# An audio tower on one core: each attention tile's chain laid over two steps

## The chip, the cores and the metric

The kernel runs on one core of a Trainium2 chip. The metric is the device time of one execution in microseconds (us), as the median of several runs. The engines are PE (TensorE, with PEld for its weight loads), DVE (VectorE), ACT (ScalarE), POOL (GpSimd) and SP (SyncE, which here only issues transfers). Each engine works through its own list of instructions in order; semaphores join the lists.

## What is computed

The reference, cut to its core (B = 64 batches of 64 features and 256 time steps, pooled in windows of 8 to 32 rows each; D = 64; 16 query heads on one key head; 8 experts):

```
scores  = einsum('bwkf,of->bwko', windows(x), w) + b
h       = sum(windows(x) * softmax(scores, axis=window), axis=window)      # (64, 32, 64)

a       = layernorm(h)
q, k, v = a @ wq.T, split(a @ wkv.T)
q, k    = rmsnorm(rope(q)) * q_norm_w, rmsnorm(rope(k)) * k_norm_w
p       = softmax(where(causal, q @ k.T / 8, -1e30))
h       = h + concat_heads(p @ v) @ wo.T

t       = layernorm(h)
probs   = softmax(t @ router_w.T);  rw, re = top_k(probs, 2);  rw = rw / rw.sum()
h       = h + t + sum_e combine[e] * (gelu(t @ w1[e] + b1[e]) @ w2[e] + b2[e])
```

## The kernel before

The 64 batches are taken as four quarters (q = 0 to 3) of 16 batches, and each quarter as four attention tiles of 4 batches: tile n = 4q + T, 16 tiles in all. The pooling is done in two halves of 32 batches; the second half's pooling lies among the tiles of quarter 0.

**The chain of a tile.** `S(n)` on TensorE makes the scores in the PSUM region P0. `by_query(n)` on VectorE transposes them into SBUF (L965) and takes each row's maximum (L968). `scale(n)` on GpSimd subtracts the maxima (L420) and multiplies by the query's root-mean-square factor (L423), which `query_scales(q)` on VectorE made for the whole quarter. `exp_out(n)` on ScalarE is the exponential (L636). `sums(n)` on VectorE sums the rows (L973) and takes the reciprocal (L974). `normalise(n)` on GpSimd multiplies by it (L430). `by_key(n)` on VectorE transposes the probabilities (L982). `PV(n)` on TensorE applies them to the values (L1283), and `attended_out(n)` on ScalarE copies the result to SBUF (in the helper line L549, like every copy). The scaled rows lie in a ring of four buffers.

**What else a quarter has.** Beside the tiles of quarter q each engine prepares quarter r = q + 1: layer norm of the pooled rows (`ln1`, on VectorE, ending in L907), its transpose `xT` (L1194), `xs_hi`, `xs_lo` and `xs_by_batch` (the layer norm's result in two precision parts, on ScalarE, VectorE and ScalarE), keys and values `kv` (L1204), the query projections `A(r, 0..3)` (L1216) with `q_out`, the rotations `D(r, 0..3)` (L1252) with `qr_out`, eight squares of the queries (four on GpSimd, L437, four on ScalarE, L617), their sums `ss` (L1235) and the transpose `ssT`; for the keys `rope` on GpSimd (L451 to L454), `keys` on VectorE (norm and gain, L935 to L943), the transpose `KT` (L1224) and `keys_in`. The experts follow one and two quarters later (f = q - 1, g = q - 2): `OP(f)`, the output projection (L1295), `y_out`, `yT` (L1304), `ln2` (L991 to L998), `x2T`, `xs2_hi`, `xs2_lo`, the router `lg`, `router`, `gate_exp`, `top2`, the hidden layer `L1` with `gelu`, the gates `cb` (L1348) with `gate_hidden` (L1047), `L2`, `zT` and `finish`. The last quarter's experts run alone at the end.

Every inverse root (`ln1`, `ln2`, `keys`, `query_scales`) is the helper `rsqrt`: eight short VectorE steps in a chain (L803 to L811). In the pooling, `score(half)` makes the window scores (L1161), `pool_softmax_begin` and `pool_softmax_end` with `pool_exp` between them the weights, `wb(half, i)` (L1172) spreads the weights over the features into PSUM, `pool_sum(half, i)` on VectorE multiplies them with the input (L874) and sums the windows, for some i with GpSimd doing the sums (`window_sum`, L472 to L476), and `hT` transposes the pooled rows.

**What sets the order.** All of it is written by hand. TensorE follows the list that `pe_order()` makes; in it each product gets a PSUM region, P0 for scores, P1 and P2 in turn for large products, B4 and B5 in turn for small ones, and a product waits until the one before it in its region has been copied out. A table `FILLERS` puts matmuls on zeros in front of some products. The other engines follow the loops over q at the end of their blocks. Where the text below speaks of rows r it means the rows of quarter r.

## Time and profile before

| | us |
|---|---|
| timed runs | 280.91, 281.78, 281.83 (median 281.78) |
| the profiled execution | 283.46 |
| its span, first to last instruction | 281.7 |
| busy in the span: PE, DVE, ACT, POOL | 209.1 (74%), 181.5 (64%), 114.4 (41%), 93.8 (33%) |
| mean granted TensorE clock | 0.82 of full speed |

A busy share is a mean over stages that have different limits, so it is read by stage; a row below gives, for a stretch of time, how long each engine was busy. The chain that ended last is spread thinly: PE 37%, DVE 33%, 13% with no wait that the profile shows, POOL 9%, ACT 3% of the span, and no line of the program above 7%. Rows of the timeline give the start in us, the duration in us, the engine, the line and operation, and in brackets the idle time of the engine just before and what ended it.

### The profile page before, as it was taken

How to read it: one execution, taken by the hardware profiler on the slowest of the kernel's cores; microseconds unless marked ns; L12 is line 12 of the kernel's file. 1: busy time of each engine (PE TensorE's matmuls, PEld its weight loads, DVE VectorE, ACT ScalarE, POOL GpSimd, SP SyncE). 2: the span in 40 equal slices, each digit the busy share in tenths (PEclk: the TensorE clock that was granted, in tenths of full speed). 3: DMA queues.
4: the chain of work that ended last, by engine and by line, in shares of the span. 5: the costliest groups of instructions: out<-in, count | busy, mean ns of one | idle time of the engine just before them, and what ended most of it. 6: DMA issues, size and time to landing. Idle time of an engine off the chain costs nothing.

```text
span 281.7 us, 4590 instructions
## 1 busy us (share of the span) xinstructions
PE 209.1 (74%) x1762; PEld 134.1 (48%) x1762; DVE 181.5 (64%) x427; ACT 114.4 (41%) x162; POOL 93.8 (33%) x106
## 2 busy tenths in 40 slices
PE   7599899758625934998793688888699377594765
PEld 3256468645415911565671265576256134152632
DVE  1068789495396139497887858898772958435452
ACT  2011294436630532377537344863741222610350
POOL 0003455056754271273561215357220344100000
PEclk9799999968965885699979599999859855779557
DMA  4799800000000000000000000000000000000000
GB/s 143 242 235 389 196 0 3 0 2 0 1 0 2 0 3 0 2 0 1 2 2 0 0 2 0 21 1 2 0 2 1 0 21 0 0 3 0 19 0 19
DMA packets 7317, 9.28 MB, mean 33 GB/s; under 512 B 1920, under 2 KB 6656, under 8 KB 7168
## 3 DMA queue, kind: packets, MB, share of 16 engines
q1 hardware_dynamic: 6464, 7.81, 9.2%
q10 hardware_dynamic: 832, 1.19, 1.6%
q8 instruction: 14, 0.23, 0.3%
q14 instruction: 7, 0.06, 0.1%
HBM read 8.47 MB, written 0.52 MB: 32 GB/s over the span
## 4 chain that ended last, share of the span: by engine, by line
PE 37%; DVE 33%; issue 13%; POOL 9%; ACT 3%; DMA 3%; SPq 1%; DVEq 0%; POOLq 0%; ACTq 0%
PE ps_P L1295 7%; PE ps_P L1252 6%; POOL sq_sb L430 4%; PE ps_B L1148 3%; PE ps_P L1283 3%; DMA x_sb<-x 3%; PE ps_B L1363 3%; PE ps_B L1161 3%; PE ps_P L1348 2%; DVE sq_sb L965 2%; DVE prod L874 2%; DVE ktmp L893 2%; DVE row_stat L973 2%; POOL sq_sb L420 1%; POOL sq_sb L437 1%
## 5 line engine op out<-in xcount | busy, mean ns | idle before, releaser
L549 ACT ACTIVATE q_sb<-ps_P 128x1024 f32<-128x1024 f32 x32 | 32.4, 1026 | 24.4 <-PE ps_P L1283 20.0
L1252 PE MATMUL ps_P<-q_sb,rot_sb 128*128 128x128 f32 x256 | 35.6, 300 | 8.4 <-DVE prod L874 8.2
L1252 PEld LDWEIGHTS ps_P<-q_sb,rot_sb 128*128 128x128 f32 x256 | 33.3, 212 | 13.0 <-issue 13.0
L420 POOL TENSOR_TENSOR sq_sb<-sq_sb,row_stat 128x512 f32<-128x512 f32 x16 | 16.8, 1047 | 62.1 <-DVE row_stat L968 62.0
L430 POOL TENSOR_TENSOR sq_sb<-sq_sb,row_stat 128x512 f32<-128x512 f32 x16 | 16.8, 1050 | 45.5 <-DVE row_stat L974 45.5
L1283 PE MATMUL ps_P<-probT,x_sb 64*128 64x512 f32 x64 | 23.8, 826 | 10.2 <-issue 7.3
L549 ACT ACTIVATE qr_sb<-ps_P 128x1024 f32<-128x1024 f32 x16 | 16.3, 1021 | 24.7 <-PE ps_P L1252 24.7
L982 DVE STREAM_TRANSPOSE probT<-sq_sb 128x512 f32<-128x512 f32 x16 | 11.4, 711 | 19.4 <-POOL sq_sb L430 19.4
L1295 PE MATMUL ps_P<-q_sb,woT 64*64 64x256 f32 x256 | 20.1, 479 | 2.1 <-ACT q_sb L549 1.1
L1216 PE MATMUL ps_P<-xs,wqT 128*128 128x512 f32 x64 | 19.0, 429 | 1.6 <-DVE prod L874 0.6
L965 DVE STREAM_TRANSPOSE sq_sb<-ps_P 128x512 f32<-128x512 f32 x16 | 11.1, 693 | 13.5 <-PE ps_P L1272 13.5
L423 POOL TENSOR_TENSOR sq_sb<-sq_sb,rq 128x512 f32<-128x512 f32 x16 | 17.2, 1074 | 7.1 <-DVE rq L811 6.0
L549 ACT ACTIVATE xs<-ps_B 128x512 fp32r<-128x512 f32 x8 | 6.6, 820 | 30.7 <-PE ps_B L1194 18.4
L973 DVE TENSOR_REDUCE row_stat<-sq_sb 128x16 f32<-128x512 f32 x16 | 10.9, 683 | 12.3 <-ACT sq_sb L636 12.2
L1295 PEld LDWEIGHTS ps_P<-q_sb,woT 64*64 64x64 f32 x256 | 12.5, 174 | 11.2 <-issue 6.7
L1148 PE MATMUL ps_B<-zeros 128*64 128x256 f32 x58 | 15.1, 415 | 1.5 <-POOL zeros L485 1.2
L1216 PEld LDWEIGHTS ps_P<-xs,wqT 128*128 128x128 f32 x64 | 11.5, 197 | 8.1 <-ACT q_sb L549 4.0
L1047 DVE TENSOR_TENSOR x_sb<-ps_P,x_sb 128x1024 f32<-128x1024 f32 x8 | 9.6, 1221 | 7.2 <-PE ps_P L1348 7.2
L1283 PEld LDWEIGHTS ps_P<-probT,x_sb 64*128 64x128 f32 x64 | 6.2, 231 | 15.0 <-issue 11.1
L1194 PE MATMUL ps_B<-cst,ln_sb 128*128 128x128 f32 x16 | 3.5, 358 | 12.7 <-DVE x_sb L953 6.7
L549 ACT ACTIVATE x_sb<-ps_B 128x256 f32<-128x256 f32 (+1 forms) x12 | 5.4, 452 | 18.1 <-PE ps_B L1363 11.2
L1338 PE MATMUL ps_P<-xs,w1s 128*128 128x512 f32 x32 | 12.2, 529 | 0.0
(151 smaller groups left out, 411.7 us busy)
## 6 DMA issues: line engine op xcount, KB each, us to landing
x_sb<-x SPq DMA_DIRECT2D x4, 512.0 KB, 8.2
x_sb<-x SPq DMA_DIRECT2D x2, 1024.0 KB, 11.8
rot_sb<-rot SPq DMA_DIRECT2D x1, 2048.0 KB, 11.7
cst<-const ACTq DMA_DIRECT2D x1, 565.0 KB, 4.0
qr_sb<-wq_t ACTq DMA_DIRECT2D x2, 256.0 KB, 6.4
woT<-wo_t SPq DMA_DIRECT2D x2, 256.0 KB, 10.9
out<-prod SPq DMA_DIRECT2D x4, 128.0 KB, 1.9
qr_sb<-w_t SPq DMA_DIRECT2D x2, 128.0 KB, 11.1
```

The lines of the kernel that those rows point to most:

```text
L420: link(nc.gpsimd.tensor_tensor(r, r, row_stat[:, n % PROB_RING, 0, :].unsqueeze(2).to_broadcast([P, H, W]), ALU.subtract))
L423: nc.gpsimd.tensor_tensor(r, r, rq[:, n, :].unsqueeze(2).to_broadcast([P, H, W]), ALU.mult).then_inc(S["logits_ready"], 1)
L430: nc.gpsimd.tensor_tensor(r, r, row_stat[:, n % PROB_RING, 2, :].unsqueeze(2).to_broadcast([P, H, W]), ALU.mult).then_inc(S["prob_ready"], 1)
L549: return nc.scalar.activation(o, i, ACT.Copy)
L965: nc.vector.transpose(prob[:, n % PROB_RING, :, :].rearrange("p (g a) s -> p g (a s)", g=2), t[:, :].rearrange("p (g n) -> p g n", g=2)[:, ...
L973: link(red(row_stat[:, n % PROB_RING, 1, :], tile_rows(n), AX, ALU.add))
L1148: mm(o[0:64, 0:256], zeros[:, 0:64], zeros[:, :], start=True, stop=True)
L1216: ins = mm(o[:, 512 * a:512 * a + 512], wqT[:, part, P * p:P * p + P], xs[:, q % 2, :], start=part == 0, stop=part == 1)
L1252: i = mm(o[:, P * t:P * t + P], rot_sb[:, 8 * k + t, :], q_sb[:, q % 2, 8 * k + t, :, :].rearrange("p a b -> p (a b)"), start=True, stop=True)
L1283: i = mm(o[:, 512 * s:512 * s + 512], values_sb[r, q % 2, T, :], probT[r, n % 2, :], start=True, stop=True)
L1295: i = mm(o[64 * h2:64 * h2 + 64, 512 * bb:512 * bb + 256], woT[r, h, :], o_sb[r, q % 2, h, :], start=a == 0, stop=a == NPAIR - 1)
L1338: ins = mm(o[:, TOK * c:TOK * c + TOK], w1s[:, part, P * pr:P * pr + P], xs[:, (s + 1) % 2, :], start=part == 0, stop=part == 1)
```

## The change

- **Two steps for a tile's chain.** On VectorE `by_key(n)` moves behind `by_query(n + 1)`. On TensorE `S(n + 1)` moves ahead: in front of the second half of the gates and `OP`, and `S(n + 2)`, `S(n + 3)` right behind `PV(n)`, `PV(n + 1)`; the next quarter's first scores are made at the end of the quarter. `query_scales(r)` is done at the end of quarter q instead of behind the first maxima of quarter r; only `query_scales(0)` stays behind `by_query(0)`, where before it stood ahead of it.
- **One chain of roots.** For quarters 1 and 2 `keys(q)` also makes the layer norm of the rows of quarter q + 1; both variances go through one `rsqrt` on 8 columns. `ln1(2)` and `ln1(3)` are gone. (`ln1(1)` stands alone, behind `keys(0)`.)
- **Squares.** For quarters 1 to 3 all eight squares are ScalarE's; GpSimd keeps four for quarter 0.
- **Pooling.** `score(1)` moves in front of `xT(0)`, where eight of eleven filler matmuls go; `pool_softmax_begin(1)` and `pool_exp(1)` move forward. `pool_sum(1, i)`, `window_sum(1, 3)` and `wb(1, i)` shift by about a step.
- At the front ScalarE copies the keys and values before most query projections, and GpSimd does `rope(0)` after one square instead of two.

The diff, cut (the loops of VectorE and TensorE in the order that the listings below show):

```diff
-FILLERS = {("score", 0): 6, ("wb", 0, 0): 8, ("hT", 0): 10, ("xT", 0): 11, ("wb", 0, 3): 1, ("A", 0, 0): 1,
+FILLERS = {("score", 0): 6, ("wb", 0, 0): 8, ("hT", 0): 10, ("xT", 0): 3, ("wb", 0, 3): 1, ("A", 0, 0): 1,
...
     add3("wb", 0, 2)
-    add1("xT", 0)
+    add("B5", "score", 1)
+    add("B4", "xT", 0)
...
             def keys(q):
+                w = NT if q == 0 or q == 3 else 2 * NT
+                ss, v, y, tmp = (stat[:, i, 0:w] for i in range(1, 5))
+                if w > NT:
+                    wait_freed(dve, "hT", q + 1)
+                    deviations(h_sb[:, NT * (q + 1):NT * (q + 2), :], NT)
+                    dev, sqd = ktmp[:, 0, :, :], ktmp[:, 1, :, :]
+                    link(tt(sqd, dev, dev, ALU.mult))
+                    red(stat[:, 1, NT:w], sqd, AX, ALU.add)
                 dve.wait_ge(S["keys_rotated"], q + 1)
...
+                link(rsqrt(y, v, tmp))
...
             for q in range(Q):
                 by_query(n)
-                if q:
-                    query_scales(q)
+                if q == 0:
+                    query_scales(0)
+                    pool_sum(1, 0)
+                else:
+                    by_key(n - 1)
                 if r < Q:
                     xs_lo(r)
...
                 sums(n + 3)
-                by_key(n + 3)
-                if r + 1 < Q:
-                    ln1(r + 1)
+                if r < Q:
+                    query_scales(r)
+            by_key(NTILES - 1)
```

On ScalarE, from the second query projection of a quarter on:

```diff
-                if r < Q:
-                    q_out(r, 1)
-                exp_out(n + 1)
-                if r < Q:
+                    q_out(r, 1)
                     q_out(r, 2)
                     q_out(r, 3)
+                    for p in range(3):
+                        q_square(r, p)
...
                 if f >= 0:
                     xs2_hi(f)
                 if r < Q:
-                    q_square(r, 1)
                     q_square(r, 3)
                     qr_out(r, 0)
                 attended_out(n + 1)
                 if r < Q:
+                    q_square(r, 4)
                     q_square(r, 5)
-                    q_square(r, 7)
                 exp_out(n + 2)
```

On GpSimd, in each quarter:

```diff
                 scale(n + 2)
-                if r < Q:
-                    squares(r, 0)
-                    squares(r, 2)
+                if q == 0:
+                    window_sum(1, 3)
                 normalise(n + 2)
-                if r < Q:
-                    squares(r, 4)
-                    squares(r, 6)
```

In the listings below the lines of after are those of the changed file, 2 to 12 off: `by_query` is L965, L968 before and L977, L980 after; `sums` L973, L974 and L985, L986; `by_key` L982 and L994.

**VectorE, quarter 1, from the sums of tile 5 on.** Before:

```order
L973 TENSOR_REDUCE row_stat<-sq_sb 128x16
L974 RECIPROCAL row_stat<-row_stat 128x16
L982 STREAM_TRANSPOSE probT<-sq_sb 128x512
L965 STREAM_TRANSPOSE sq_sb<-ps_P0 128x512
L968 TENSOR_REDUCE row_stat<-sq_sb 128x16
L1004 TENSOR_TENSOR xs<-ps_B4,xs 64x512
L935 TENSOR_REDUCE stat<-key_tmp 128x4
L936 TENSOR_SCALAR stat<-stat 128x4
L803 TENSOR_SCALAR stat<-stat 128x4
```

The same place in the changed kernel:

```order
L985 TENSOR_REDUCE row_stat<-sq_sb 128x16
L986 RECIPROCAL row_stat<-row_stat 128x16
L977 STREAM_TRANSPOSE sq_sb<-ps_P0 128x512
L980 TENSOR_REDUCE row_stat<-sq_sb 128x16
L994 STREAM_TRANSPOSE probT<-sq_sb 128x512
L1016 TENSOR_TENSOR xs<-ps_B4,xs 64x512
L885 TENSOR_REDUCE stat<-h_sb 128x4
L886 SCALAR_TENSOR_TENSOR ktmp<-stat,h_sb 128x256
L937 TENSOR_TENSOR ktmp<-ktmp 128x256
L938 TENSOR_REDUCE stat<-ktmp 128x4
L940 TENSOR_REDUCE stat<-key_tmp 128x4
L942 TENSOR_SCALAR stat<-stat 128x4
```

The transpose of tile 5's probabilities has moved behind tile 6's scores and maxima, and the first four steps of the layer norm of quarter 3's rows stand ahead of the keys' own sum.

**TensorE, quarter 0, around the scores of tile 3** (`L1267` and `L1272` before, `L1279` and `L1284` after; `L1252` and `L1264` are the rotations). Before:

```order
L1172 MATMUL ps_P2<-pool_ws,row_sel 128x256 x4
L1283 MATMUL ps_P1<-probT,x_sb 128x512 x2
L1252 MATMUL ps_P2<-q_sb,rot_sb 128x128 x8
L1252 MATMUL ps_P1<-q_sb,rot_sb 128x128 x8
L1224 MATMUL ps_B5<-cst,kn 128x128 x4
L1267 MATMUL ps_P0<-onehot_bf,mask_bf 32x256 x8
L1272 MATMUL ps_P0<-qr_sb,x_sb 32x256 x8
```

In the changed kernel:

```order
L1184 MATMUL ps_P1<-pool_ws,row_sel 128x256 x4
L1198 MATMUL ps_B4<-cst,pooledT 128x128 x2
L1264 MATMUL ps_P2<-q_sb,rot_sb 128x128 x8
L1295 MATMUL ps_P1<-probT,x_sb 128x512 x2
L1279 MATMUL ps_P0<-onehot_bf,mask_bf 32x256 x8
L1284 MATMUL ps_P0<-qr_sb,x_sb 32x256 x8
L1264 MATMUL ps_P2<-q_sb,rot_sb 128x128 x8
L1264 MATMUL ps_P1<-q_sb,rot_sb 128x128 x8
```

Tile 3's scores now follow `PV(1)` directly, ahead of two rotations and the keys' transpose.

**GpSimd, quarter 1, tiles 6 and 7.** Before:

```order
L420 TENSOR_TENSOR sq_sb<-sq_sb,row_stat 128x512
L423 TENSOR_TENSOR sq_sb<-sq_sb,rq 128x512
L437 TENSOR_TENSOR sq_sb<-q_sb 128x512 x2
L430 TENSOR_TENSOR sq_sb<-sq_sb,row_stat 128x512
L437 TENSOR_TENSOR x_sb<-q_sb 128x512 x2
```

In the changed kernel:

```order
L422 TENSOR_TENSOR sq_sb<-sq_sb,row_stat 128x512
L425 TENSOR_TENSOR sq_sb<-sq_sb,rq 128x512
L432 TENSOR_TENSOR sq_sb<-sq_sb,row_stat 128x512
L422 TENSOR_TENSOR sq_sb<-sq_sb,row_stat 128x512
L425 TENSOR_TENSOR sq_sb<-sq_sb,rq 128x512
```

The four squares between and behind tile 6's rows are gone from GpSimd.

## Rows read from the trace of the kernel before

**Rows 1.** Busy us (and instructions) by stage: PE, PEld, DVE, ACT, POOL; clock, DMA.

```profile
0.00:65.35 65.35, 53.84 (x392) 35.55 (x393) 40.80 (x87) 22.19 (x35) 18.54 (x27) 0.92 0.45 131
65.35:108.70 43.35, 23.95 (x244) 17.56 (x243) 23.13 (x46) 16.10 (x22) 22.73 (x25) 0.78 0.00 1
108.70:155.53 46.83, 36.94 (x369) 24.75 (x369) 37.52 (x96) 25.91 (x36) 20.00 (x21) 0.86 0.00 1
155.53:201.58 46.05, 38.31 (x395) 25.21 (x395) 36.44 (x85) 25.15 (x35) 19.82 (x21) 0.94 0.01 4
201.58:243.69 42.11, 28.99 (x210) 15.28 (x210) 28.57 (x72) 14.07 (x20) 12.68 (x12) 0.67 0.01 4
243.69:281.70 38.01, 27.05 (x154) 15.77 (x154) 15.04 (x46) 11.01 (x17) 0.00 (x0) 0.68 0.02 8
```

**Rows 2.** Waits of VectorE, 65.35 to 108.70: us in total, times, longest.

```profile
DVE row_stat L973 <- ACT sq_sb L636: 7.9, 2, 5.0
DVE probT L982 <- POOL sq_sb L430: 7.3, 4, 4.1
DVE sq_sb L965 <- PE ps_P L1272: 4.8, 1, 4.8
```

**Rows 3.** Timeline, from tile 6's normalised rows to tile 7's first scaling step.

```profile
140.04 1.05 POOL L430 TENSOR_TENSOR sq_sb<-sq_sb,row_stat 128x512 f32<-128x512 f32 x1 [3.15 <-DVE row_stat L974]
...
141.05 2.04 POOL L437 TENSOR_TENSOR x_sb<-q_sb 128x512 f32<-128x512 f32 x2
141.12 0.71 DVE L982 STREAM_TRANSPOSE probT<-sq_sb 128x512 f32<-128x512 f32 x1 [0.71 <-POOL sq_sb L430]
141.76 0.67 DVE L965 STREAM_TRANSPOSE sq_sb<-ps_P 128x512 f32<-128x512 f32 x1
142.47 0.69 DVE L968 TENSOR_REDUCE row_stat<-sq_sb 128x16 f32<-128x512 f32 x1
...
143.24 1.05 POOL L420 TENSOR_TENSOR sq_sb<-sq_sb,row_stat 128x512 f32<-128x512 f32 x1 [0.15 <-DVE row_stat L968]
```

**Rows 4.** Groups of ScalarE's instructions: exponentials and squares; busy us, mean ns.

```profile
L636 ACT ACTIVATE sq_sb<-sq_sb 128x512 f32<-128x512 f32 x16 | 10.0, 625 | 2.7 <-POOL sq_sb L423 2.5
...
L617 ACT ACTIVATE sq_sb<-q_sb 128x512 f32<-128x512 f32 x10 | 5.8, 637 | 0.0
```

**Rows 5.** Timeline, three steps of the keys' root in quarter 1.

```profile
134.96 0.96 DVE L804 TENSOR_TENSOR stat<-stat 128x4 f32<-128x4 f32 x1
...
135.96 0.96 DVE L805 TENSOR_TENSOR stat<-stat 128x4 f32<-128x4 f32 x1
136.95 0.16 DVE L806 SCALAR_TENSOR_TENSOR stat<-stat 128x4 f32<-128x4 f32 x1
```

**Rows 6.** Timeline, start of quarter 1: TensorE after a gap, PV(3), attended_out(3).

```profile
108.93 1.08 PE L1194 MATMUL ps_B<-cst,ln_sb 128*128 128x128 f32 x4 [6.05 <-DVE ln_sb L907]
...
109.95 2.08 PE L1283 MATMUL ps_P<-probT,x_sb 64*128 64x512 f32 x4
...
112.07 1.02 ACT L549 ACTIVATE q_sb<-ps_P 128x1024 f32<-128x1024 f32 x1 [0.98 <-PE ps_P L1283]
```

**Rows 7.** Timeline, layer norm of quarter 2's rows: first step, root's start, last step.

```profile
104.53 0.38 DVE L887 TENSOR_REDUCE stat<-h_sb 128x4 f32<-128x256 f32 x1
...
106.31 0.17 DVE L899 TENSOR_SCALAR stat<-stat 128x4 f32<-128x4 f32 x1
...
108.10 0.69 DVE L907 TENSOR_TENSOR ln_sb<-ktmp,stat 128x512 f32<-128x512 f32 x1
```

**Rows 8.** Stages as in rows 1, cut to OP(0) and OP(1).

```profile
113.15:118.73 5.58, 5.58 (x73) 3.26 (x81) 2.70 (x4) 1.59 (x2) 2.10 (x2) 0.66 0.02 3
162.90:166.58 3.68, 3.68 (x66) 2.80 (x68) 2.08 (x4) 1.35 (x2) 1.05 (x1) 1.00 0.02 4
```

**Rows 9.** Timeline, tile 0: transposed scores, row sums.

```profile
57.63 0.70 DVE L965 STREAM_TRANSPOSE sq_sb<-ps_P 128x512 f32<-128x512 f32 x1
...
62.54 0.68 DVE L973 TENSOR_REDUCE row_stat<-sq_sb 128x16 f32<-128x512 f32 x1
```

**Rows 10.** Waits of GpSimd in the whole span, for the query roots.

```profile
POOL sq_sb L423 <- DVE rq L811: 6.0, 3, 2.0
```

More of the change, by code:

```diff
@@ L152, in pe_order @@
             add2("cb", g, 0)
+        add("P0", "S", n + 1)
+        if g >= 0:
             add2("cb", g, 1)
@@ L496, in _ @@
             squares(0, 0)
+            rope(0)
             squares(0, 2)
-            rope(0)
             squares(0, 4)
@@ L698, in _ @@
             copy(routerT[:, 0, :], router_raw).then_inc(S["weights_hi"], 1)
+            xs_by_batch(0)
             q_out(0, 0)
+            kv_out(0)
+            q_out(0, 1)
             h_out(1)
-            xs_by_batch(0)
-            q_out(0, 1)
             q_out(0, 2)
-            kv_out(0)
             q_out(0, 3)
@@ L710, in _ @@
             q_square(0, 7)
-            for k in range(1, 3):
-                qr_out(0, k)
+            qr_out(0, 1)
+            qr_out(0, 2)
             ssq_out(0)
+            keys_in(0)
             qr_out(0, 3)
-            keys_in(0)
-            pool_exp(1)
             for q in range(Q):
@@ L756, in _ @@
                     qr_out(r, 1)
+                    q_square(r, 6)
+                    q_square(r, 7)
                     qr_out(r, 2)
@@ L931, in keys @@
             def keys(q):
[L933 to L939 removed]
+                w = NT if q == 0 or q == 3 else 2 * NT
[6 more added lines that the diff above has]
+                    red(stat[:, 1, NT:w], sqd, AX, ALU.add)
+                dve.wait_ge(S["keys_rotated"], q + 1)
+                link(red(stat[:, 1, 0:NT], key_tmp[:, :, :], AX, ALU.add))
+                if w > NT:
+                    ts(stat[:, 2, NT:w], stat[:, 1, NT:w], 1.0 / D, EPS_LN, ALU.mult, ALU.add)
+                link(ts(stat[:, 2, 0:NT], stat[:, 1, 0:NT], 1.0 / D, EPS_RMS, ALU.mult, ALU.add))
+                link(rsqrt(y, v, tmp))
+                a = ktmp[:, 1, :, :]
+                link(tt(a, k_sb[:, :, :], bc(stat[:, 3, 0:NT], D), ALU.mult))
                 if q:
@@ L1081, in _ @@
                 if q == 0:
-                    pool_sum(1, 0)
+                    pool_sum(1, 1)
                 sums(n)
@@ L1085, in _ @@
                     expert_selectors()
+                by_query(n + 1)
                 by_key(n)
-                by_query(n + 1)
+                if q == 0:
+                    pool_sum(1, 2)
                 if f >= 0:
                     ln2(f)
-                if q == 0:
-                    pool_sum(1, 1)
                 sums(n + 1)
@@ L1095, in _ @@
                     finish(g)
+                if q == 0:
+                    pool_sum(1, 3)
+                by_query(n + 2)
                 by_key(n + 1)
-                if q == 0:
-                    pool_sum(1, 2)
-                by_query(n + 2)
                 if f >= 0:
@@ L1104, in _ @@
                     keys(r)
-                if q == 0:
-                    pool_sum(1, 3)
                 sums(n + 2)
```

70 lines of the change are left out of this document (34 added, 36 removed).

## The prediction

> **What bounds the kernel now.** I read the stage table first [rows 1]. I cut it where VectorE starts the row maxima of attention tile 1, 4, 8 and 12, where the last probability transpose ends, and at the end. No engine is full in any stage: between 65.35 and 243.69 us VectorE is the busiest or nearly so, with 23.13 of 43.35 us, 37.52 of 46.83, 36.44 of 46.05 and 28.57 of 42.11. So the middle is bound by a chain that hops between engines, and what it costs is VectorE's own work plus VectorE's waits. The waits come next: in the first stage 7.9 us for ScalarE's exponentials, 7.3 for GpSimd's normalised rows, 4.8 for TensorE's scores, 20.0 together [rows 2]; that is the whole idle time of the stage. Then one tile change in time [rows 3]: GpSimd normalises tile 6 (140.04, 1.05 us), VectorE has nothing to do until it can transpose it (141.12), only then turns to tile 7's scores (141.76 and 142.47), and only then GpSimd can subtract tile 7's maxima (143.24). While GpSimd normalises, VectorE idles; while VectorE does its three steps, GpSimd has nothing of the tile chain. That is what the change overlaps.
>
> **The new step.** In the changed order VectorE does tile n+1's transpose and maxima (0.67 + 0.69) while GpSimd normalises tile n (1.05), and tile n's second transpose (0.71) while GpSimd scales tile n+1. Taken alone, a step loses the wait of about 1.1 us and the 0.7 us that now lies beside GpSimd: 1.8 us, 27 us over 15 steps. It does not get that much, because ScalarE's order holds exp(n+1) behind attended_out(n), which needs PV(n), which needs the transpose that now comes later: 0.71 for the transpose, up to 2.08 for PV (half of it at the full clock), 1.02 for attended_out and 0.63 for the exponential [rows 3, 4, 6], 3.4 to 4.4 us after the normalise, against two scalings of 1.05 and the exponential, 2.7. So I sum by stage, VectorE's work and its waits apart.
>
> **Head, to 65.35.** The second half's pooling scores come some 10 us earlier on TensorE, in the place of eight of the eleven filler matmuls, so TensorE's way from the first query projections to the rotations loses them; the fillers' going costs nothing, since real matmuls stand where they kept the engine busy. The layer norm of rows 1 moves behind the keys, and the query roots behind the first row maxima. Followed instruction by instruction, that brings the first transpose from 57.63 [rows 9] to about 53.6, 4 us. Then most of it is given back: the query roots (about 3 us, GpSimd's subtract of 1.05 and the 2.0 that it waits for them in a later quarter [rows 3, 10]) and the first pooling product with its sum now stand ahead of xs_lo(1) on VectorE; ScalarE's xs_by_batch(1) waits for that, and exp(0) is queued behind xs_by_batch. I get sums(0) about 1 us later than its 62.54 [rows 9], and, since nothing then stands between it and tile 1's maxima, tile 1 at 64.9 instead of 65.35. **Term: -0.5** (between -4, if exp(0) is not held, and +2).
>
> **Quarter 0, 43.35 us.** Of the 20.0 us of waits [rows 2]: the 4.8 for the scores goes, as S(3) is now in front of D(1,1) to D(1,3), KT and the squares' sums. The 7.3 for GpSimd goes: three waits of 1.1 are filled by the next tile's maxima, and the one of 4.1 (window_sum and rope ahead of normalise(1)) turns into a wait of 2.5 for wb(1,3), which stands on TensorE behind A(1,1) to A(1,3) and which pool_sum(1,3), now ahead of tile 2's maxima, needs. Of the 7.9 for exponentials the first (2.9) shrinks to 1.5, exp(1) still being behind attended_out(0); the second (5.0) becomes 3.0: exp(3) behind attended_out(2) behind PV(2) behind the late transpose. New waits 2.5 + 1.5 + 3.0 = 7.0. The work stays about level: the layer norm of rows 2 (104.53 to 108.8, 4.3 us) goes, and 2.5 of it, all but the root from 106.31 to 108.10, returns inside the keys' chain [rows 7]; the query roots of quarter 1 (2.7) come in; and 1 to 2 of stalls go, since GpSimd no longer squares. **Term: -13** (between -7 and -17: half of the waits returning, or most of the 7 going too).
>
> **Quarter 1, 46.83.** Work: the layer norm of rows 3 saves 4.3 - 2.5 = 1.8. The keys' chain is full of stalls: its 4-element steps take 0.96 while GpSimd squares and 0.16 once it has stopped [rows 5]; three such stalls are 2.4 us, and GpSimd's squares go to ScalarE. Query roots no longer beside a subtract: -0.4. In all -4.5 by the chain. Waits: the four on GpSimd of about 1.1 go, but exp(4) now is behind PV(3) (2.08), attended_out(3) and xs_by_batch(2) (1.02 each, taking one for the other) and its own 0.63: after the second transpose 4.8 us, of which xs_lo hides 0.9, so 3.9 stay. The layer norm after attention waits 2.6 for OP (5.58 [rows 8]), y_out and yT, and 0.8 for xs2_hi behind three squares on ScalarE. 7.3 in place of 6.7 (9.3 of idle time less the short gaps of 96 instructions [rows 1]). **Term: -3.9** (-8 to 0).
>
> **Quarter 2, 46.05.** Work -3.4: the stalls of keys(3), of the query roots and of the layer norm after attention, which no longer runs beside a scaling; the same chain through PV(7), cb, OP, L2 and yT ends the wait before the layer norm, and xs2_hi behind three squares costs up to 1.9. Waits 8.2 in place of 7.3, counted as above. **Term: -2.4** (-6 to +1).
>
> **Quarter 3, 42.11.** The query roots are gone from here (-3.1); the waits grow from 11.6 to 13.3, as cb now is behind PV(11), which needs the late transpose (+4), while those on GpSimd shrink by 2.4. **Term: -1.4** (-5 to +2). The 38.0 us behind the last transpose are the same instructions: **0**.
>
> **ScalarE and the squares.** Twelve squares come to ScalarE at 0.64 [rows 4], 2.5 us in each of quarters 0 to 2, on an engine with 16.1 to 25.9 us busy in a stage [rows 1]. What they push is named above (two squares ahead of exp, 1.3; three ahead of xs2_hi, 1.9); the rest lies while ScalarE waits for rotations. If that cover is gone they cost 3 x 2.5 = 7.5.
>
> **Does the new overlap collide?** During the two GpSimd squares at 141.05 the transposes took 0.71 and 0.67 and the maxima 0.69 [rows 3], as alone: they don't. The keys' small steps do [rows 5], and the doubled keys(1) now runs beside scale(2) and window_sum(1,3); I leave it 2 us of such stalls in quarter 0's term.
>
> The Trainium skill, SBUF — State Buffer, "Who interferes with whom", says that a VectorE instruction with two SBUF inputs contends with a GpSimd instruction that reads SBUF, and that the one that comes second is blocked until the other ends. By that rule every two-input step of keys(1) that starts beside those five GpSimd instructions waits one out: an estimate of 4 us in place of 2, and the sum would be 264. The rows show such stalls in three steps of a chain of eight, not in all [rows 5], so I keep 2.
>
> **Sum.** -0.5 - 13 - 3.9 - 2.4 - 1.4 = -21.2: span 281.7 to 260.5. The profiled execution was 283.46, 1.76 outside its span, so 262.3; the median of the timed runs is 281.78, 1.7 below it, which would give 260.6. What I have not seen costs more often than it gives, so I take **262.0**.
>
> **Rivals.**
> *The waits come back* (20%). Every engine works in order, and following the new order by hand I found few waits for regions of PSUM; one overlooked makes everything behind it late. If the exponential is late by one more microsecond on each of 8 steps and the squares lose their cover (some 3), the time is about 273. For it: rows 2 show that ScalarE was the largest wait already. Against it: S(3) needs no such luck.
> *The added wait outweighs* (4%, slower). On VectorE tile n's second transpose is now queued behind the wait for S(n+1). Where S(n+1) is late, PV(n), attended_out(n) and exp(n+1) are late with it; before, only tile n+1 was. The scores were waited for four times, 4.8 us in quarter 0 [rows 2]. If each of 15 steps lost 1.6 us that way, 24 us, all is given back: about 285. It decides from 1.4 us a step. Against it: S(n+1) now stands right behind PV(n-1) or A(r,0), and needs only a region freed two steps earlier.
> *A faster TensorE* (15%). OP(0) took 5.58 us at a mean granted clock of 0.66 of full speed, so mostly at 1.2 GHz and then at 2.4, not long after TensorE had stood still for 6.05 us; OP(1) took 3.68 at 1.00, all at 2.4 GHz [rows 6, 8]. With shorter gaps more of it runs at the high level: one or two OPs of 1.9, a PV of 1.0 and a quarter of the some 36 us of waits that I left (7.0 + 7.3 + 8.2 + 13.3) are 12: 250. The stages with most idle time have 0.78 and 0.67, the fullest 0.94 [rows 1]. The Trainium skill, TensorE: Matmul & The Clock Gate, "What's actually happening", has the gate closed by default and opened by activity; by that a denser order is paid twice, and the rows agree so far.
> *The order gives nothing* (1%): the steps are bound as before and only the stalls go, about 280.
>
> **How the numbers follow.** The forecast's own range is 256 to 268, with 60%. The range adds two thirds of the waits' rival (13%) and half of the faster one (8%): 253 to 274. About 0.5% is what a measurement of this kernel can tell from no change: faster 0.95, same 0.01, slower 0.04.
>
> **What would show it.** Right: tile 4's row maxima start near 95 instead of 108.7, tile 8's near 138, tile 12's near 182; the wait for scores in quarter 0 is gone; small steps of the keys take 0.16 to 0.2; GpSimd's wait for the query roots (3 times, 2.0) is gone [rows 10]; exp(4) ends its step's wait. Wrong: the transposes or maxima beside GpSimd take over 0.8; VectorE waits over 1.4 us for scores in most steps; xs2_hi or exp is late by several squares.

## The result, and the profile after

The changed kernel took 248.79 us (three runs, 248.78 to 249.74), the kernel before 281.78: a ratio of 0.885, 95% interval 0.881 to 0.889. That is 33.0 us less, where 19.8 were forecast, and 4.2 below the low end of the range. The profiled execution is one of the runs: 248.79 us, span 247.0, mean granted clock 0.90 (0.82 before).

Medians below leave out the two executions that count as slow, one of `two_alone` (270.00 us) and one of the kernel before beside `s_alone` (283.35).

The stages of the trace after, cut at the same events as in [rows 1] (the transpose of the scores just ahead of the row maxima of tile 1, 4, 8 and 12, the end of the last probability transpose, the end); columns as there, so the last three are the granted clock, the DMA share and GB/s:

```profile
0.00:62.12 62.12, 47.86 (x373) 31.66 (x374) 41.45 (x87) 21.38 (x31) 17.40 (x27) 0.97 0.47 137
62.12:91.00 28.88, 23.16 (x251) 16.84 (x250) 21.59 (x46) 20.31 (x30) 20.05 (x22) 0.96 0.01 1
91.00:131.71 40.71, 34.28 (x369) 23.00 (x369) 31.91 (x88) 25.47 (x38) 15.79 (x17) 0.92 0.01 2
131.71:174.79 43.08, 37.61 (x391) 24.62 (x391) 32.77 (x85) 28.25 (x42) 16.05 (x17) 0.92 0.01 5
174.79:212.23 37.44, 24.56 (x210) 12.65 (x210) 24.73 (x64) 13.66 (x20) 12.63 (x12) 0.77 0.01 4
212.23:247.00 34.77, 23.10 (x154) 14.36 (x154) 15.01 (x46) 10.94 (x17) 0.00 (x0) 0.80 0.02 8
```

Against [rows 1]: quarter 0 lost a third. In quarters 1 and 2 it is VectorE's own work that shrank (37.52 to 31.91, 36.44 to 32.77). And the last row has as many instructions on every engine as before, yet takes 34.77 us in place of 38.01, at a clock of 0.80 in place of 0.68. Together the stages shrank by 34.7 us, not 33.0, as the traced execution of before was 1.7 above its median.

VectorE's longest waits after (us in total, times, longest), of the whole span:

```profile
DVE prod L1003 <- PE ps_B L1316: 14.0, 4, 5.9
DVE x_sb L1059 <- PE ps_P L1360: 11.3, 6, 3.2
DVE row_stat L985 <- ACT sq_sb L632: 11.1, 6, 3.7
...
DVE probT L994 <- POOL sq_sb L432: 1.2, 1, 1.2
```

The wait for GpSimd's normalised rows came to 19.4 us over the whole span before (ahead of L982); it is one piece of 1.2 now. What is left waits for TensorE's results, in the first three rows directly or through ScalarE. The chain that ended last says it too; the shares of the span, after:

```profile
PE 59%; DVE 16%; issue 10%; ACT 9%; DMA 4%; SPq 1%; DVEq 0%; ACTq 0%
```

TensorE had 37% of it before, VectorE 33%, GpSimd 9%. GpSimd is gone, and TensorE is now what most of the chain runs through.

### The profile page after: what moved, and what is told of

Its sections match the earlier page's. It is cut to its first block, busy times and chain, and to the rows that moved or that the text cites. A ratio compares the mean times of both kernels' runs of the same rounds, so it can differ in the third digit from the quotient of the medians.

```text
span 247.0 us, 4540 instructions
## 1 busy us (share of the span) xinstructions
PE 190.6 (77%) x1746; PEld 123.1 (50%) x1746; DVE 167.4 (68%) x411; ACT 120.0 (49%) x174; POOL 81.9 (33%) x94
## 4 chain that ended last, share of the span: by engine, by line
PE 59%; DVE 16%; issue 10%; ACT 9%; DMA 4%; SPq 1%; DVEq 0%; ACTq 0%
PE ps_P L1264 12%; PE ps_P L1295 7%; PE ps_P L1307 6%; PE ps_P L1228 4%; DMA x_sb<-x 4%; ACT q_sb L545 3%; PE ps_B L1375 3%; PE ps_B L1247 3%; PE ps_P L1284 3%; PE ps_B L1160 3%; PE ps_P L1360 2%; PE ps_B L1332 2%; PE ps_B L1173 2%; PE ps_B L1316 2%; ACT x_sb L677 2%
## 5 line engine op out<-in xcount | busy, mean ns | idle before, releaser
L1295 PE MATMUL ps_P<-probT,x_sb 64*128 64x512 f32 x64 | 22.5, 783 | 22.6 <-issue 22.2
L1264 PE MATMUL ps_P<-q_sb,rot_sb 128*128 128x128 f32 x256 | 31.0, 278 | 3.1 <-ACT q_sb L545 3.1
L1264 PEld LDWEIGHTS ps_P<-q_sb,rot_sb 128*128 128x128 f32 x256 | 29.3, 192 | 5.4 <-issue 5.4
L985 DVE TENSOR_REDUCE row_stat<-sq_sb 128x16 f32<-128x512 f32 x16 | 10.9, 682 | 11.2 <-ACT sq_sb L632 11.1
L1307 PE MATMUL ps_P<-q_sb,woT 64*64 64x256 f32 x256 | 16.0, 403 | 0.2 <-ACT q_sb L545 0.2
L1160 PE MATMUL ps_B<-zeros 128*64 128x256 f32 x42 | 12.7, 458 | 1.7 <-POOL zeros L487 1.2
L1307 PEld LDWEIGHTS ps_P<-q_sb,woT 64*64 64x64 f32 x256 | 10.3, 144 | 6.4 <-issue 1.9
L872 DVE TENSOR_TENSOR prod<-ps_P,x_sb 128x1024 f32<-128x1024 f32 x8 | 9.8, 1222 | 3.8 <-PE ps_P L1184 3.7
L994 DVE STREAM_TRANSPOSE probT<-sq_sb 128x512 f32<-128x512 f32 x16 | 11.2, 702 | 1.2 <-POOL sq_sb L432 1.2
L977 DVE STREAM_TRANSPOSE sq_sb<-ps_P 128x512 f32<-128x512 f32 x16 | 11.1, 695 | 0.8 <-PE ps_P L1284 0.8
L1284 PE MATMUL ps_P<-qr_sb,x_sb 64*32 64x256 f32 x256 | 11.6, 435 | 0.0
```

What stands on the lines that cost most here:

```text
L977: nc.vector.transpose(prob[:, n % PROB_RING, :, :].rearrange("p (g a) s -> p g (a s)", g=2), t[:, :].rearrange("p (g n) -> p g n", g=2)[:, ...
L994: nc.vector.transpose(probT[:, n % 2, :], flat_rows(n)).then_inc(S["prob_moved"], 1)
L1160: mm(o[0:64, 0:256], zeros[:, 0:64], zeros[:, :], start=True, stop=True)
L1264: i = mm(o[:, P * t:P * t + P], rot_sb[:, 8 * k + t, :], q_sb[:, q % 2, 8 * k + t, :, :].rearrange("p a b -> p (a b)"), start=True, stop=True)
L1284: i = mm(o[W * j4:W * j4 + W, 512 * h2:512 * h2 + 256], keys_sb[r, b, :], qr_sb[r, b, :, :].rearrange("p a t -> p (a t)"), start=False, st ...
L1295: i = mm(o[:, 512 * s:512 * s + 512], values_sb[r, q % 2, T, :], probT[r, n % 2, :], start=True, stop=True)
```

## Experiments: what each part is worth

Times are medians; the runs of before beside them had medians of 280.9 to 281.9 us. Stage rows and waits are of one traced execution each.

**One step again (`one_step`).** In each of the four tiles:

```diff
-                by_query(n + 1)
-                by_key(n)
+                by_key(n)
+                by_query(n + 1)
```

> The changed kernel with one thing undone: on VectorE tile n's second transpose stands again ahead of tile n+1's first transpose and maxima; roots, squares, pooling, the score order on TensorE and the place of the query roots stay as changed. Theory (the two-step order is the main part): each of 15 steps again waits about 1.1 us for the normalised rows, and the 0.7 us transpose again lies in the row, while the exponentials come up to 1.5 us earlier: some 0.5 to 1.2 us a step, 8 to 18 in all, 257 to 267 us. Rival (the pieces around it are the gain, the order is even): 247 to 252 us.

258.01 us: 9.2 back, inside the theory's range, at its low end. The profiled execution was its fastest, 255.59, 6.8 above the changed kernel's; 1.9 of that lie in the tail, which the next section comes to. Its stages, quarters 0 to 3:

```profile
63.89:95.83 31.94, 21.78 (x246) 15.52 (x245) 22.20 (x46) 19.51 (x27) 19.05 (x21) 0.93 0.01 1
95.83:137.93 42.10, 33.44 (x369) 22.48 (x369) 34.32 (x88) 26.18 (x39) 16.29 (x17) 0.95 0.01 2
137.93:180.57 42.64, 37.47 (x391) 24.58 (x391) 33.94 (x86) 29.29 (x44) 16.13 (x17) 0.94 0.01 5
180.57:217.13 36.56, 24.89 (x210) 12.92 (x210) 24.95 (x63) 12.22 (x18) 12.65 (x12) 0.77 0.01 4
```

1.8 us are lost in the head, 3.1 and 1.4 in quarters 0 and 1; quarters 2 and 3 are 0.4 and 0.9 shorter than with two steps. Waits are only part of the loss: VectorE's busy time is 173.0 us in place of 167.4, for the same 411 instructions. In quarters 2 and 3, if my reading of the chain holds, the late transpose, PV and attended_out cost as much as the overlap gives.

**The order alone (`two_alone`), the scores alone (`s_alone`).** The kernel before with both lists reordered, and with TensorE's list alone; the edit to VectorE's list is the one above, reversed. TensorE's, cut:

```diff
         add2("PV", n)
+        add("P0", "S", n + 2)
...
         add2("PV", n + 1)
+        add("P0", "S", n + 3)
...
             add1("ssT", r)
+            add("P0", "S", n + 4)
```

> The kernel before with the two-step order alone: VectorE's by_key(n) behind by_query(n + 1), and S(n + 1) on TensorE where the changed kernel has it; squares, roots, query roots and pooling as before. Theory A (the parts add up; undone in the changed kernel the order cost about 9 us): 270 to 274 us. Theory B (with GpSimd's squares behind normalise(n + 2), TensorE's sum of squares, and with it PV(n + 2) and the exponential of tile n + 3, wait for GpSimd, so the order alone gains little): 276 to 282 us.

> The kernel before with the scores alone moved ahead: S(n + 1) on TensorE where the changed kernel has it, VectorE's order as before. It splits the 13 us that the two-step order alone gave. Theory A (most of that is the wait for scores, 4.8 us in quarter 0, 13.5 in all): 272 to 276 us. Theory B (most of it is VectorE's own order, the transpose and maxima beside GpSimd's normalise): 278 to 282 us.

267.67 us for both, 14.2 below its before; 274.16 for the scores alone, 7.1 below. Theory A of both runs holds, and the first goes past it. But the scores did not pay where I looked: quarter 0 of `s_alone` took 42.64 (43.35 before), its wait of 4.8 us for S(3) [rows 2] replaced by a longer one for the exponentials (12.1 in place of 7.9). They paid in quarter 3. Stages of `s_alone`, quarters 0 and 3:

```profile
64.37:107.01 42.64, 23.92 (x244) 17.66 (x243) 23.03 (x46) 15.98 (x22) 22.74 (x25) 0.82 0.00 1
...
198.03:235.49 37.46, 23.85 (x210) 12.81 (x210) 27.50 (x72) 14.29 (x21) 12.62 (x12) 0.82 0.01 5
```

42.11 became 37.46. There, in the trace of before, VectorE waited 5.4 us in one piece for the scores of tile 13, queued on TensorE behind both halves of the gates and OP(2) (waits, 201.58 to 243.69):

```profile
DVE sq_sb L965 <- PE ps_P L1272: 5.4, 1, 5.4
DVE probT L982 <- POOL sq_sb L430: 5.1, 5, 1.2
```

Not all of these gains are the order's own. The tail, whose instructions neither edit touches, took 34.74 us in the trace of `two_alone` (clock 0.79) and 35.41 in that of `s_alone` (0.74), in place of 38.01 (0.68), and quarter 3 of `s_alone` ran at 0.82 in place of 0.67: part is TensorE's clock.

**Squares back on GpSimd (`squares_back`), squares alone (`squares_alone`), the sum of squares behind PV (`squares_back_ss`).**

```diff
+                if r < Q:
+                    squares(r, 0)
+                    squares(r, 2)
                 normalise(n + 2)
+                if r < Q:
+                    squares(r, 4)
+                    squares(r, 6)
```

ScalarE's list loses these four. The second moves them the other way in the kernel before. The third has the edit shown, and in TensorE's list `add1("ss", r)` behind `add2("PV", n + 2)` instead of in front.

> The changed kernel with the squares of quarters 1 to 3 as before, four on GpSimd and four on ScalarE. Theory (GpSimd's squares stall VectorE's small steps): the keys' steps take 0.96 again in three places a quarter, 2 to 2.5 us in each of three quarters on VectorE, less what ScalarE gains by 2.5 us of squares fewer: 251 to 256 us, VectorE's busy time 5 us up. Rival (VectorE's lower busy time has another cause; ScalarE's squares cost as much as they save): 247 to 250 us.

> The kernel before with the squares alone moved: all eight of quarters 1 to 3 on ScalarE, in the changed kernel's places. Theory A (the squares' 11.8 us are their own: no stalls of VectorE's small steps, and no 2 us in GpSimd's row between a tile's normalise and the next subtract): 269 to 273 us. Theory B (they are worth that only with the two-step order, since with one step GpSimd has time to spare): 275 to 281 us.

> The changed kernel with four squares a quarter back on GpSimd, which cost 11.8 us, and TensorE's sum of squares moved from in front of PV(n + 2) to behind it. Theory A (most of the 11.8 is a queue: the sum waits for GpSimd's last squares, PV(n + 2) stands behind it, and with it the exponential of tile n + 3, for which VectorE then waited 7.4 us in quarter 0 in place of 2.8): 252 to 257 us. Theory B (it is GpSimd's 2 us between two tiles and VectorE's stalled small steps): 258 to 262 us.

260.58, 277.86 and 257.48 us. Put back into the changed kernel the squares cost 11.8 us, more than my range; moved alone in the kernel before they give 4.0 (ratio 0.986, interval 0.983 to 0.990), which is Theory B there. The trace of `squares_back`, quarter 0, shows both ways in which they cost:

```profile
80.32 2.03 POOL L439 TENSOR_TENSOR sq_sb<-q_sb 128x512 f32<-128x512 f32 x2
80.42 0.96 DVE L807 SCALAR_TENSOR_TENSOR stat<-stat 128x8 f32<-128x8 f32 x1
...
81.42 0.96 DVE L808 SCALAR_TENSOR_TENSOR stat<-stat 128x8 f32<-128x8 f32 x1
...
86.74 2.04 POOL L439 TENSOR_TENSOR x_sb<-q_sb 128x512 f32<-128x512 f32 x2
...
88.73 1.05 POOL L422 TENSOR_TENSOR sq_sb<-sq_sb,row_stat 128x512 f32<-128x512 f32 x1
88.87 1.93 PE L1250 MATMUL ps_B<-sq_sb,cst 128*32 128x128 f32 x32 [4.00 <-issue]
...
92.16 1.13 PE L1298 MATMUL ps_P<-probT,x_sb 64*128 64x512 f32 x4
...
94.91 0.69 DVE L988 TENSOR_REDUCE row_stat<-sq_sb 128x16 f32<-128x512 f32 x1 [7.35 <-ACT sq_sb L638]
```

The two steps of 0.96 are stalls like those of [rows 5]; VectorE's busy time in the span is 173.85 us in place of 167.45, 6.4 more. And at 86.74 GpSimd squares while tile 3's maxima have been ready since about 86.9; it subtracts them at 88.73. TensorE's sum of squares starts behind the squares, at 88.87 after 4.0 us of standing still, PV(2) behind the sum, tile 3's exponential behind that, and VectorE waits 7.35 us. The same row in the changed kernel's own trace:

```profile
87.12 0.69 DVE L985 TENSOR_REDUCE row_stat<-sq_sb 128x16 f32<-128x512 f32 x1 [2.84 <-ACT sq_sb L632]
```

Moving the sum behind PV gives back 3.1 of the 11.8, and 257.48 lies between the ranges of the two theories. But the edit does not take the queue away. ScalarE copies the sum's result, and in its list that copy still stands ahead of attended_out(2). In the trace of `squares_back_ss`:

```profile
87.45 1.55 PE L1299 MATMUL ps_P<-probT,x_sb 64*128 64x512 f32 x4 [2.79 <-issue]
...
92.16 0.39 ACT L552 ACTIVATE ssq_sb<-ps_B 128x128 f32<-128x128 f32 x1 [6.86 <-PE ps_B L1251]
92.34 1.06 ACT L552 ACTIVATE q_sb<-ps_P 128x1024 f32<-128x1024 f32 x1
...
93.94 0.69 DVE L989 TENSOR_REDUCE row_stat<-sq_sb 128x16 f32<-128x512 f32 x1 [6.59 <-ACT sq_sb L639]
```

PV(2) is done at 89.0, attended_out(2) starts at 92.34, and VectorE waits 6.59 us for tile 3's exponential, 7.35 with the sum in front. So 3.1 is the least that the queue is worth, and Theory A did not get its test. VectorE's busy time stays 6.3 above that of the changed kernel; how the 11.8 divide is open.

**Two chains of roots (`roots_apart`).** In `keys` the width is `w = NT` always, and:

```diff
+                if 1 <= q + 1 < Q - 1:
+                    ln1(q + 2)
                 if r < Q:
                     query_scales(r)
```

> The changed kernel with the layer norm of rows 2 and 3 again a chain of its own, ln1(2) and ln1(3) ahead of the query roots at the end of quarters 0 and 1; everything else as changed. Theory (my terms): a chain of 4.3 us returns and 2.5 us leave the keys' chain, 1.8 us in each of two quarters, all on VectorE's row: 251 to 254 us. Rival (VectorE waits there anyway, the chain is hidden): 247 to 250 us.

254.88 us, 6.1 back, more than the theory's 3.6. VectorE in `roots_apart`, end of quarter 0:

```profile
88.35 0.69 DVE L985 TENSOR_REDUCE row_stat<-sq_sb 128x16 f32<-128x512 f32 x1 [4.18 <-ACT sq_sb L632]
...
89.24 0.36 DVE L885 TENSOR_REDUCE stat<-h_sb 128x4 f32<-128x256 f32 x1
...
93.46 0.69 DVE L905 TENSOR_TENSOR ln_sb<-ktmp,stat 128x512 f32<-128x512 f32 x1
```

The layer norm (89.24 to 94.1, 4.9 us) lies bare, after VectorE has just stood still for 4.18. Merged into the keys it makes the keys longer (7.1 us from 74.27 to 81.40 in the trace after, 5.5 in `roots_apart`, there with stalls of their own) and the wait that follows shorter, 2.84. I had charged the full 2.5 us of the merged part; it adds 1.6, and 1.3 of that takes up idle time.

**Query roots at the front (`scales_front`), scores of the pooling late (`score_late`).** `query_scales(q)` again behind `by_query(n)` of its own quarter; `score(1)` again behind `A(0,3)`, with eleven filler products, its exponential and softmax behind the keys.

> The changed kernel with the query roots of quarters 1 to 3 again behind the first row maxima of their quarter instead of at the end of the quarter before. Theory: GpSimd's second scaling step of tiles 4, 8 and 12 waits for them again, 2 to 2.7 us three times, 5 to 8 us in all: 253 to 257 us. Rival (at the end of the quarter they lie on the row as much as here): 247 to 251 us.

> The changed kernel with the second half's pooling scores back behind A(0,3), their exponential and softmax behind the keys, and eleven filler products ahead of xT(0) as before. Theory (tile 0's earlier start of 4.7 us is given back before tile 1 in any case): 248 to 251 us. Rival (the move brings the second half's weights, so wb(1,i) and the sums of quarter 0, forward): tile 0 and tile 1 2 to 4 us later, 251 to 255 us.

250.10 and 252.67 us. The roots' place is worth 1.3 us at most, as the rival said: the runs of the two kernels overlap (249.34 to 251.42, 248.78 to 249.74). In the traces the stages disagree with the total: `scales_front` came to its last transpose 1.5 us sooner after tile 1 (148.60 us against 150.11), and then its tail took longer:

```profile
210.78:248.50 37.72, 25.52 (x154) 14.99 (x154) 14.99 (x46) 12.15 (x18) 0.00 (x0) 0.71 0.02 8
```

By these two traces the end of the quarter was not the better place and the tail's clock hid it; `scales_warm`, below, does not bear that out. `score_late` showed tile 1 at 66.48, 3.6 later than the changed kernel once the input's arrival (first pooling score 0.73 later) is taken out: the rival's case. Without the early scores the head would lose.

Undone one at a time the parts cost 9.2 + 11.8 + 6.1 + 3.9 + 1.3 = 32.3 us. That this comes near 33.0 is no proof that the parts add up: the squares cost 11.8 in the changed kernel and give 4.0 in the one before, the early scores of `s_alone` were not undone, and each total contains its own tail.

## Experiments: the clock

The kernels of this section add matmuls on zeros (`keep_busy`) where TensorE stands still; for that a product claims its PSUM region ahead of the wait for its input. From the table of `after_warm_half`:

```diff
-           ("hT", 1): 1, ("x2T", 3): 1}
+           ("hT", 1): 1, ("x2T", 3): 8, ("kv", 1): 13, ("PV", 3): 9, ("PV", 7): 4, ("PV", 11): 2,
+           ("x2T", 2): 5, ("PV", 13): 6, ("PV", 14): 5, ("PV", 15): 4, ("lg", 3): 3, ("cT", 3): 3}
```

`after_warm` has about twice as many, `scales_warm` the same on `scales_front`, `one_step_warm` nearly the same on `one_step` (none ahead of PV(7) and PV(11)); `before_warm`, `before_warm_full` and `before_warm_fit` are the kernel before with such products in its own gaps.

> The changed kernel with matmuls on zeros in the places where TensorE stands still for 1.5 to 7 us in front of kv(1), PV(3), PV(7), PV(11), x2T(2), PV(13) to PV(15), x2T(3), lg(3) and cT(3); nothing else differs, so each addition is extra work in a gap. Theory (TensorE's clock is a term of the sum): products behind these gaps run at 2.4 GHz: kv(1) 1.97 to 1.1, A(1,0) 2.02 to 1.14, PV(3), PV(7), PV(11), PV(13) to PV(14) 2.08 to 1.13, OP(0) 4.84 to 3.7, L1(3) 3.71 to 2.1, the last quarter's experts 2 us shorter; 238 to 243 us. Rival (what follows the gaps is not on the path, or the matmuls push it back): 247 to 252 us.

> The kernel before with matmuls on zeros in TensorE's gaps from the last transpose of tile 11 on (in front of PV(11), x2T(2), PV(13) to PV(15), cT(2), x2T(3), lg(3), cT(3)). Theory (what the forecast missed behind tile 12 is the clock): OP(2) 6.12 to 3.7, OP(3) 4.77 to 3.7, the second half of the tail 1.5 to 2.5 shorter; from tile 12's maxima to the end 80.1 becomes 72 to 76, the whole 273 to 277 us. Rival (the miss there is the order of the products, not their speed): 279 to 284 us.

> The changed kernel with about half as many matmuls on zeros in the same gaps as in the earlier run, where one product of the table turned out as two passes of 0.22 us, 0.44 together, and overran the gaps (11.4 us in a gap of 6.9). Now sized to end inside each gap. Theory (the clock is on the path): 239 to 244 us, the tail about 33. Rival (what the clock gives is hidden behind VectorE's row): 246 to 250 us.

> The same sized matmuls on zeros, and the query roots again at the front of their quarter. That placement shortened the way from tile 1 to the last transpose by 1.5 us in its own run, and ended 1.3 us slower since the tail, the same instructions, took 37.7 in place of 34.8 us at a granted clock of 0.71 in place of 0.80. Theory (the two are independent, and the added matmuls take the clock's part away): 1 to 2 us below the run beside it, 238 to 242 us. Rival (the roots' place is worth nothing): equal to the run beside it.

> The kernel before with sized matmuls on zeros in its own gaps, in front of wb(1,0), kv(1), hT(3), xT(2), xT(3), KT(2), KT(3) and everything behind PV(11); one gap of 8.25 us, in which TensorE waits for a PSUM region, can't be filled. It gives the kernel before a TensorE near 2.4 GHz, as the run with sized matmuls has for the changed kernel, 241.7. Theory A (some 8 us of the 33 are the clock that the denser order brought along; with the clock level in both, the difference is 25 or less): 265 to 270 us. Theory B (the clock is no part of the difference; the matmuls give both kernels the same 7): 273 to 277 us, difference 32 to 35.

> As the last run on the kernel before, without the products on zeros in front of xT(3) and PV(11), where the PSUM region came free only at the end of the gap so that they ran 6 us past it, and with fewer in front of PV(13) to PV(15). Theory A (the clock is some 8 us of the difference between the two kernels; the gaps that can be filled give the kernel before 7 or more): 270 to 274 us, its tail 33 to 34. Theory B (the kernel before gains in the tail alone): 275 to 278 us, tail 33 to 34, the stages between as they were.

> The sized matmuls on zeros in the changed kernel with VectorE's one-step order (none in front of PV(7) and PV(11), whose region comes free only as they start). Against the 241.7 us of the same with two steps it gives what VectorE's order alone is worth with TensorE's clock high in both. Theory (5 to 7 us: with the clock low it was 9.2, 1.9 of it in the tail): 246 to 249 us. Rival (the two-step order gains mostly by keeping the clock high): 242 to 245 us.

Three of the seven missed by my own sizing. `after_warm` took 263.66 us, `before_warm` 282.87, `before_warm_full` 282.47: one product is two passes, 0.44 us, and where its PSUM region comes free late it starts only then. TensorE in `after_warm`, ahead of kv(1), a gap of 6.94 us in the changed kernel:

```profile
53.52 11.44 PE L1161 MATMUL ps_B<-zeros 128*64 128x256 f32 x52
64.89 1.11 PE L1218 MATMUL ps_B<-wkvT,xs_b 128*128 128x128 f32 x8
```

kv(1) ran in 1.11 us (1.97 in the changed kernel), but some 4 us late. These three say what overfilling costs and nothing on the clock's worth.

The sized ones do: `after_warm_half` 241.69 us, 7.1 below the changed kernel (0.861 of before, interval 0.854 to 0.867), and the fastest here; `scales_warm` 241.96, so with the products the roots' place is worth nothing; `before_warm_fit` 275.25, 6.7 below before (0.976, 0.970 to 0.982). The tails of the two sized ones and the stages of `after_warm_half`:

```profile
63.21:91.09 27.88, 24.12 (x261) 17.22 (x260) 21.48 (x46) 19.62 (x29) 20.00 (x22) 1.00 0.01 1
91.09:129.62 38.53, 32.80 (x375) 22.59 (x372) 31.91 (x88) 25.36 (x37) 15.77 (x17) 1.00 0.01 2
129.62:171.80 42.18, 38.60 (x399) 25.86 (x399) 32.77 (x85) 28.34 (x42) 16.05 (x17) 0.96 0.01 5
171.80:206.53 34.73, 29.78 (x254) 16.43 (x254) 24.73 (x64) 13.58 (x20) 12.63 (x12) 1.00 0.02 5
206.53:239.50 32.97, 24.97 (x180) 14.77 (x180) 14.99 (x46) 11.02 (x17) 0.00 (x0) 1.00 0.03 9
```

And `before_warm_fit`, quarter 3 and tail:

```profile
198.78:238.53 39.75, 31.94 (x242) 16.77 (x242) 28.48 (x72) 14.08 (x20) 12.69 (x12) 0.86 0.01 4
238.53:271.50 32.97, 25.68 (x180) 15.12 (x180) 14.96 (x46) 11.04 (x17) 0.00 (x0) 0.97 0.03 9
```

With the clock high both tails take 32.97 us. So the 3.24 us by which the tail shrank go with TensorE's clock. But the whole difference did not shrink, as Theory A of `before_warm_full` and of `before_warm_fit` said it would: 275.25 - 241.69 = 33.6 us. The two are not at one level, though: the mean clock is 0.94 in the one and 0.99 in the other, and quarters 0 and 3 of `before_warm_fit` stayed at 0.84 and 0.86. What the kernel before gains lies, by its trace (10.1 below that of before, more than the medians), mostly in its tail (5.0) and quarter 3 (2.4); what the changed kernel gains lies in every stage behind the head (1.0, 2.2, 0.9, 2.7, 1.8).

`one_step_warm`, 253.84 us, is 4.2 below `one_step`, and by its trace most of that is the tail (33.97 for 36.67). Its four quarters stayed where they were; three of them, quarters 0, 1 and 3:

```profile
63.23:95.14 31.91, 24.21 (x251) 16.73 (x252) 22.18 (x46) 18.38 (x26) 19.03 (x21) 0.95 0.00 1
95.14:137.26 42.12, 33.19 (x375) 22.66 (x373) 34.29 (x88) 26.08 (x39) 16.29 (x17) 0.98 0.01 2
...
179.65:216.23 36.58, 30.91 (x243) 16.96 (x244) 24.93 (x63) 12.20 (x18) 12.63 (x12) 0.88 0.01 4
```

31.94, 42.10 and 36.56 without the products, 31.91, 42.12 and 36.58 with them. In quarters 0 and 1 that says little, as the clock had only 0.02 and 0.03 to rise; in quarter 3 it rose from 0.77 to 0.88 and the time stayed, while with two steps it rose from 0.77 to 1.00 and 2.7 us went. That fits a tile's turn that runs through VectorE and GpSimd with one step (13.9 us of waits for GpSimd's rows in the quarters of `one_step`) and through PV, attended_out and the exponential with two; shown it is in that one quarter at most. With the products in both (a mean clock of 0.95 here, 0.99 in `after_warm_half`) VectorE's order is worth 253.84 - 241.69 = 12.1 us, not the 5 to 7 I expected; some of that may be the difference in clock.

## Why the prediction was right and wrong

By its own steps, in us of the profiled executions (busy and idle time of VectorE by the stage rows):

| stage | forecast | measured | what the difference is |
|---|---|---|---|
| head | -0.5 | -3.2 | 1.6 arrival of the input, 1.7 the order |
| quarter 0 | -13 | -14.5 | work -1.5 (forecast level), waits -13 as forecast |
| quarter 1 | -3.9 | -6.1 | work -5.6 for -4.5, waits -0.5 for +0.6 |
| quarter 2 | -2.4 | -3.0 | work -3.7 for -3.4, waits +0.7 for +0.9 |
| quarter 3 | -1.4 | -4.7 | work -3.8 for -3.1, waits -0.8 for +1.7 |
| tail | 0 | -3.2 | TensorE's clock |

In all -34.7 where the sum had -21.2. The forecast then took 262.0 in place of the sum's 260.6, which made the miss 1.4 larger.

**Right.** The mechanism and most sizes. While GpSimd normalises, VectorE does the next tile's maxima, and the wait for it is gone; transposes and maxima beside GpSimd are not slowed (the transposes' means are 695 and 702 ns after, 693 and 711 before). The price I put on it, the exponential behind attended_out behind PV, is what is left: exp(4) was waited for 3.7 us (3.9 forecast), exp(3) 2.8 (3.0), the layer norm after attention in quarter 1 2.2 (2.6). The waits of quarter 0 came to 6.3 us where 7.0 were forecast, though not piece by piece: exp(1) was waited for 0.6 (1.5 forecast), the pooling product 2.0 (2.5), and another 0.8 for a pooling product was not in the sum. Tile 4, 8 and 12 started at 91.0, 131.7 and 174.8 (near 95, 138 and 182 forecast), tile 0 at 51.3 (53.6).

**The tail, "the same instructions: 0".** This step failed. The instructions are the same; their time is not. TensorE at the start of the tail, before:

```profile
236.30 3.72 PE L1338 MATMUL ps_P<-xs,w1s 128*128 128x512 f32 x8
241.00 0.61 PE L1328 MATMUL ps_B<-cst,gate 128*16 128x128 f32 x4 [0.97 <-DVE gate L1041]
243.80 2.08 PE L1283 MATMUL ps_P<-probT,x_sb 64*128 64x512 f32 x4 [2.20 <-issue]
...
247.81 4.77 PE L1295 MATMUL ps_P<-q_sb,woT 64*64 64x256 f32 x64
```

and after:

```profile
206.77 2.67 PE L1350 MATMUL ps_P<-xs,w1s 128*128 128x512 f32 x8
209.53 0.60 PE L1340 MATMUL ps_B<-cst,gate 128*16 128x128 f32 x4
212.34 1.13 PE L1295 MATMUL ps_P<-probT,x_sb 64*128 64x512 f32 x4 [2.20 <-issue]
...
215.56 3.68 PE L1307 MATMUL ps_P<-q_sb,woT 64*64 64x256 f32 x64 [0.21 <-ACT q_sb L545]
```

After the same pause of 2.20 us PV(15) takes 2.08 us in one trace, at 1.2 GHz, and 1.13 in the other, at 2.4. I had used this very reading for OP(0) [rows 8], and named the clock a rival at 15%, 250 us; I should have let it into the sum wherever the order in front of a stage changes, as the bounds of a term that I wrote down as 0. [rows 1] shows the tail at 0.68, next to the lowest.

**Quarter 3.** I let the waits grow by 1.7; they fell by 0.8. Two things. OP(2) in the trace of before and in that of after:

```profile
207.52 6.12 PE L1295 MATMUL ps_P<-q_sb,woT 64*64 64x256 f32 x64 [0.22 <-DVE x_sb L1047]
...
181.54 3.68 PE L1307 MATMUL ps_P<-q_sb,woT 64*64 64x256 f32 x64
```

It took 2.4 us less, at 2.4 GHz throughout (granted clock 1.00, 0.59 before), and the layer norm behind it waited 2.9 us; my sum had OP at its old price. And GpSimd's waits shrank by 3.9, from the 5.1 shown above to 1.2, not by 2.4. OP(2) and the tail are 5.7 us by the clock; with these at their old price the time would be 254.5, an estimate, and inside the range.

**VectorE's work.** Over four stages 14.7 us went, 11 were forecast. The 1.5 of quarter 0 are a matter of the cuts: a pooling product of 1.2 us now lies in the head, where the sum had it too without taking it out here, and a transpose of 0.7 in quarter 1. The rest was undersized. Over the whole span `squares_back` returns 6.4 us, `one_step` 5.6 and `roots_apart` 3.5, together more than the 14.1 that went, so the parts overlap. The sum counted the order mainly in waits; as work it had only the query roots (0.4) and a layer norm beside a scaling. In the other direction the 2 us that I left for stalls of the doubled keys were 1.4: its product of deviations took 1.15 us where `roots_apart` shows 0.42 for the same step alone, and three small steps took 0.7 more together. The Trainium skill, SBUF — State Buffer, "Who interferes with whom", has a two-input step that comes second wait until GpSimd's instruction ends, 4 us by my estimate. The trace after agrees in two places: that product of deviations (75.17 to 76.32) and a step of the root (78.42 to 78.70) ended just behind the GpSimd steps beside them (76.05 and 78.67). The estimate was too high because GpSimd's window sums ended at 78.67 and most of the chain ran behind them.

**Head.** From VectorE's first step on the pooling scores to tile 1 the trace of before has 50.6 us, that of after 49.0, `two_alone` 48.9, `one_step` 50.6: VectorE's order is the whole of it, 1.7. The 4.7 us by which tile 0 starts sooner were given back, as forecast; `score_late` shows that without the early scores 3.6 us would have been lost. The other 1.6 are the input, which arrived sooner in the one trace.

**The rival.** "A faster TensorE" gave the nearest time, yet it is not shown to explain the 33 us: with the sized products in both kernels, at mean clocks of 0.94 and 0.99, they differ by 33.6. What it explains is the tail's 3.2 us and the 2.4 of OP(2). The products gave the kernel before 6.7 us, the changed one 7.1 and `one_step` 4.2, so the change did not make the clock worth much more than it was before. The Trainium skill, TensorE: Matmul & The Clock Gate, "What's actually happening", says that activity opens the gate; the sized products agree with that, raising the mean granted clock from 0.90 to 0.99.

Still open is what decided the tail's clock in a given execution. `scales_front` and `one_step` have tails of 37.7 and 36.7 us at 0.71 and 0.70, `squares_back` and `roots_apart` 34.6 and 34.8 at 0.80, with the same instructions there. Executions of one kernel differ too: the traced one of `one_step` took 255.59 us at a mean clock of 0.88, the other four 257.65 to 258.95 at 0.86 or 0.87.
